# Two of the four squares of the FFN's hidden layer move from VectorE to ScalarE, and the instruction orders change with them

## The edit

`hidden_squares` for blocks 2 and 3 leaves VectorE's list and becomes an activation with `Square` on ScalarE, with the same waits and the same semaphore. In tile 0 the two come behind the four gelus and a table load; in tile 1 each comes right behind its gelu. All engines' lists are put in another order, over the whole kernel; the calls themselves, and the number of `stay_warm`, stay what they were. The core of the diff (of the reordered calls, those around the FFN):

```diff
 # GpSimd
             hidden_squares(0, 0)
             hidden_squares(0, 1)
+            add_input(1)
             hidden_sum(0)
             ffn_input(0)
...
 # TensorE
             ffn_up(0, 0)
             ffn_up(0, 1)
-            chunk_front(15)
+            project_out(12)
             ffn_up(0, 2)
             ffn_up(0, 3)
             chunk_back(14)
-            project_out(12)
             ffn_down(0, 0)
             ffn_down(0, 1)
+            chunk_front(15)
+            turn_y(13)
             ffn_sums(0, 0)
             ffn_sums(0, 1)
-            turn_y(13)
             ffn_down(0, 2)
...
             ffn_up(1, 2)
+            ffn_up(1, 3)
             ffn_down(1, 0)
-            ffn_up(1, 3)
-            stay_warm(flat4(p_diff), G)
             ffn_down(1, 1)
-            stay_warm(flat4(p_diff), G)
             ffn_down(1, 2)
-            ffn_down(1, 3)
             ffn_sums(1, 0)
             ffn_sums(1, 1)
             keys(1, 1)
-            stay_warm(flat4(p_diff), G)
+            ffn_down(1, 3)
...
 # ScalarE
+            def hidden_squares(t, b_):
+
+                act.wait_ge(hid_ready, t * FB + b_ + 1)
+                if b_ == 2:
+                    at(act, hss_full, 2 * t)
+                    if t == 0:
+                        act.wait_ge(down_tern, 1)
+                f(hsq[:, b_, :], hid[:, b_, :], ACT.Square).then_inc(hsq2_ready, 1)
+
...
             gelu(0, 0)
             gelu(0, 1)
-            squares(12)
-            squares(13)
             gelu(0, 2)
             gelu(0, 3)
             tables("natural_log_exp")
+            hidden_squares(0, 2)
             gated_rstd(12)
+            hidden_squares(0, 3)
...
             gelu(1, 2)
+            hidden_squares(1, 2)
             gelu(1, 3)
-            values_leave(0)
+            hidden_squares(1, 3)
             tables("natural_log_exp")
             key_weights(1, 0)
+            values_leave(0)
             hidden_root(1)
...
 # VectorE
-            def hidden_squares(t, b_):
-
-                dve.wait_ge(hid_ready, t * FB + b_ + 1)
-                if b_ == 2:
-                    at(dve, hss_full, 2 * t)
-                    if t == 0:
-                        dve.wait_ge(down_tern, 1)
-                v.tensor_tensor(hsq[:, b_, :], hid[:, b_, :], hid[:, b_, :], ALU.mult).then_inc(hsq2_ready, 1)
-
...
+            residual(12)
+            hidden_sum(0)
             chunk_front(15)
-            hidden_squares(0, 2)
-            hidden_squares(0, 3)
-            hidden_sum(0)
-            residual(12)
...
+            clip_weights(0, 0)
             ffn_norm(1)
+            take_own(0)
+            clip_weights(0, 1)
             ffn_low(1)
-            clip_weights(0, 0)
-            clip_weights(0, 1)
-            hidden_squares(1, 2)
-            hidden_squares(1, 3)
             hidden_sum(1)
             ffn_out(1)
             clip_weights(1, 0)
+            x2_norm(1)
             clip_weights(1, 1)
-            x2_norm(1)
-            take_own(0)
             clip_weights(2, 0)
-            clip_weights(2, 1)
```

More of the change, by code:

```diff
@@ L424, in _ @@
             steps(1)
+            gated_wout(0)
             steps(2)
             steps(3)
-            gated_wout(0)
+            gated_wout(1)
             carried_taps(0)
-            gated_wout(1)
+            masked(0)
             decayed(0)
-            masked(0)
+            decayed(1)
             masked(1)
+            masked(2)
             fade(1)
-            decayed(1)
+            decayed(2)
             steps(4)
             steps(5)
-            masked(2)
-            decayed(2)
+            fade(2)
+            steps(6)
+            decayed(3)
             masked(3)
-            steps(6)
-            fade(2)
             fade(3)
-            decayed(3)
+            masked(4)
+            fade(4)
+            steps(7)
             decayed(4)
-            fade(4)
-            masked(4)
             decayed(5)
@@ L449, in _ @@
             fade(5)
-            steps(7)
-            fade(6)
             masked(6)
             decayed(6)
+            fade(6)
             steps(8)
+            add_input(0)
             decayed(7)
             fade(7)
+            masked(7)
+            carried_taps(1)
             steps(9)
-            add_input(0)
-            masked(7)
             steps(10)
             steps(11)
-            carried_taps(1)
             masked(8)
@@ L467, in _ @@
             fade(9)
+            fade(10)
             masked(10)
-            add_input(1)
             decayed(10)
-            fade(10)
             decayed(11)
             steps(12)
+            steps(13)
             masked(11)
             fade(11)
-            steps(13)
             steps(14)
+            fade(12)
             masked(12)
-            steps(15)
-            fade(12)
             decayed(12)
             decayed(13)
+            steps(15)
             masked(13)
             masked(14)
+            fade(13)
             decayed(14)
-            fade(13)
             fade(14)
@@ L489, in _ @@
             hidden_squares(0, 1)
+            add_input(1)
             hidden_sum(0)
             ffn_input(0)
+            masked(15)
             fade(15)
-            masked(15)
             decayed(15)
@@ L819, in _ @@
             stay_warm(p_out)
+            stay_warm(p_out)
             project_dt(0)
@@ L834, in _ @@
             stay_warm(p_out)
+            stay_warm(p_out)
             differences(2)
-            stay_warm(p_out)
             project_z(0, 0)
             project_z(0, 1)
-            stay_warm(p_out)
             stay_warm(p_out)
@@ L844, in _ @@
             project_x(1, 2)
+            chunk_back(0)
+            chunk_front(2)
+            project_x(1, 1)
+            turn_y(0)
             project_x(1, 0)
-            chunk_back(0)
-            project_x(1, 1)
-            chunk_front(2)
+            chunk_back(1)
             differences(3)
-            chunk_back(1)
-            turn_y(0)
             chunk_front(3)
+            project_out(0)
             sums(1)
-            project_out(0)
+            chunk_back(2)
             differences(4)
-            chunk_back(2)
             turn_y(1)
             project_z(1, 0)
+            project_z(1, 1)
             project_out(1)
-            project_z(1, 1)
             chunk_front(4)
+            chunk_back(3)
             turn_y(2)
-            chunk_back(3)
+            differences(5)
             project_out(2)
             chunk_front(5)
-            differences(5)
             turn_y(3)
@@ L872, in _ @@
             chunk_back(5)
+            turn_y(4)
+            turn_in(2)
+            differences(7)
             chunk_front(7)
-            turn_in(2)
-            turn_y(4)
-            differences(7)
             project_dt(2)
@@ L879, in _ @@
             project_x(2, 2)
+            turn_y(5)
             chunk_back(6)
             project_x(2, 1)
-            turn_y(5)
             project_x(2, 0)
@@ L886, in _ @@
             project_out(5)
+            chunk_back(7)
             differences(9)
-            mean_weight(1)
-            chunk_back(7)
             turn_y(6)
@@ L894, in _ @@
             project_z(2, 1)
+            turn_y(7)
+            mean_weight(1)
             chunk_front(9)
-            turn_y(7)
             chunk_back(8)
@@ L905, in _ @@
             project_x(3, 0)
+            project_out(8)
+            project_dt(3)
             project_x(3, 1)
-            project_dt(3)
-            project_out(8)
             differences(11)
+            turn_y(9)
             project_x(3, 2)
-            turn_y(9)
             chunk_back(10)
+            project_out(9)
             project_z(3, 0)
             project_z(3, 1)
-            project_out(9)
+            turn_y(10)
             chunk_back(11)
+            project_out(10)
             differences(12)
-            turn_y(10)
             sums(3)
             chunk_front(12)
-            project_out(10)
+            turn_y(11)
             differences(13)
-            turn_y(11)
             chunk_front(13)
@@ L928, in _ @@
             chunk_front(14)
+            turn_y(12)
             differences(15)
-            turn_y(12)
             ffn_turn(0)
@@ L949, in _ @@
             turn_y(14)
+            stay_warm(flat4(p_diff), G)
+            stay_warm(flat4(p_diff), G)
             project_out(14)
+            x2_turn(0)
+            turn_y(15)
             stay_warm(flat4(p_diff), G)
-            x2_turn(0)
-            stay_warm(flat4(p_diff), G)
-            turn_y(15)
             project_out(15)
             keys(0, 0)
-            values_turn(0)
+            stay_warm(flat4(p_diff), G)
+            stay_warm(flat4(p_diff), G)
+            stay_warm(flat4(p_diff), G)
             stay_warm(flat4(p_diff), G)
@@ L960, in _ @@
             keys(0, 1)
+            values_turn(0)
+            stay_warm(flat4(p_diff), G)
             ffn_turn(1)
-            stay_warm(flat4(p_diff), G)
             keys(1, 0)
```

(171 more changed lines are left out.)

## The program it belongs to

```python
x = layernorm(x + mamba2_two_layers(x))            # x: (2, 1024, 128) f32
# the FFN, with ternary weights
def ternary_linear(x, w):                          # w in {-1, 0, 1} by a threshold
    rms = sqrt(sum(x * x, -1)) / sqrt(d)
    return (x / (rms + 1e-8)) @ w.T
h = gelu(ternary_linear(x, w_up))                  # 128 -> 512
x = layernorm(x + ternary_linear(h, w_down))       # 512 -> 128; needs sum(h * h)
x = layernorm(x + time_mix_attention(x))           # RWKV: 1024 channels, K, V, R
x = layernorm(x + mixture_of_experts(x))           # 16 experts, the best 4
```

## Where the time went without the edit

| | us |
|---|---|
| time, median of 3 runs | 199.14 (198.82 to 225.73) |
| time of the profiled execution | 198.88 |
| its span, slowest core | 197.1 |
| PE busy | 184.8 (94%) |
| DVE busy | 157.1 (80%) |
| ACT busy | 128.3 (65%) |
| POOL busy | 89.5 (45%) |
| chain that ended last | PE 48%, DVE 25%, ACT 14% |

### Its profile

How to read it: one execution, slowest core, us unless ns; L and a number is a source line. 1 busy time by engine, 2 the same in 40 slices (tenths; PEclk the granted TensorE clock), 3 DMA queues, 4 the chain that set the end, 5 groups by cost and what they waited for, 6 DMA issues and landing times.

```text
span 197.1 us, 3525 instructions; the slowest of 8 cores (195.1 to 197.1 us)
## 1 busy us (share of the span) xinstructions
PE 184.8 (94%) x1116; PEld 145.8 (74%) x1116; DVE 157.1 (80%) x445; ACT 128.3 (65%) x308; POOL 89.5 (45%) x124
## 2 busy tenths in 40 slices
PE   7899999999999999989999889999999999899990
PEld 3557778878767876777789665888687789787890
DVE  3388388988889899996878875559589999984983
ACT  2277887995889956987694256734667467945431
POOL 5048749565479448559579300870025252200000
PEclk9999999999999999999999999999999999999999
DMA  5699991000000000000000000000000000000000
GB/s 79 169 268 276 276 318 67 0 5 0 0 0 3 2 0 0 5 0 0 0 5 0 0 0 3 0 0 0 3 3 0 0 0 3 0 0 3 0 0 27
DMA packets 3704, 7.47 MB, mean 38 GB/s; under 512 B 1507, under 2 KB 1763, under 8 KB 3559
## 3 DMA queue, kind: packets, MB, share of 16 engines
q1 hardware_dynamic: 3687, 7.26, 13.0%
HBM read 7.12 MB, written 0.13 MB: 37 GB/s over the span
## 4 chain that ended last, share of the span: by engine, by line
PE 48%; DVE 25%; ACT 14%; issue 7%; DMA 3%; SPq 1%; DVEq 0%; ACTq 0%
DVE acc L1567 4%; PE p_diff L576 4%; PE turn L553 4%; DMA x<-in_x 3%; PE p_y L608 3%; ACT L1172 3%; PE turn L718 2%; PE p_out L632 2%; DVE run L1796 2%; PE p_ds L809 2%; DVE w L1809 2%; PE turn L676 2%; PE p_gt L676 2%; PE turn L794 2%; PE p_ds L613 2%
## 5 line engine op out<-in xcount | busy, mean ns | idle before, releaser
L1567 DVE SCALAR_TENSOR_TENSOR acc<-turn,par,acc 128x511 f32<-128x511 f32 (+2 forms) x36 | 25.9, 742 | 2.3 <-ACT acc L1125 1.8
L336 POOL TENSOR_TENSOR mt<-gm,L 128x512 f32<-128x512 f32 x16 | 20.3, 1270 | 10.5 <-ACT L L1138 7.2
L311 POOL TENSOR_TENSOR st<-a,cst 128x512 f32<-128x512 f32 x16 | 16.9, 1062 | 15.0 <-DVE a L1552 12.2
L397 POOL TENSOR_TENSOR w<-run,w 128x512 f32<-128x512 f32 x8 | 10.8, 1349 | 28.0 <-DVE run L1796 28.0
L1172 ACT ACT_TABLE_LOAD x16 | 20.5, 1283 | 0.3
L576 PE MATMUL p_diff<-st,cst 128*128 128x512 f32 x32 | 16.7, 602 | 0.1
L608 PE MATMUL p_y<-xdt,mt 128*128 128x64 f32 x128 | 16.2, 269 | 0.0
L608 PEld LDWEIGHTS p_y<-xdt,mt 128*128 128x128 f32 x128 | 15.5, 192 | 0.2 <-POOL mt L336 0.2
L355 POOL TENSOR_TENSOR faded<-state,decay 128x256 f32<-128x256 f32 x14 | 8.6, 612 | 9.9 <-DVE state L1599 7.3
L632 PE MATMUL p_out<-wout,yT 128*128 128x128 f32 x64 | 10.9, 293 | 2.0 <-ACT yT L1194 1.8
L553 PE MATMUL turn<-u,win 128*128 128x512 f32 x24 | 12.0, 600 | 0.4 <-DVE raw L1540 0.4
(11 more groups left out here) (291 smaller groups left out, 534.6 us busy)
## 6 DMA issues: line engine op xcount, KB each, us to landing
watt<-in_watt SPq DMA_DIRECT2D x1, 1536.0 KB
win<-in_win SPq DMA_DIRECT2D x2, 322.0 KB, 5.3
x<-in_x SPq DMA_DIRECT2D x2, 256.0 KB, 4.4
wvn<-in_wvn SPq DMA_DIRECT2D x1, 512.0 KB
wo<-in_wo SPq DMA_DIRECT2D x1, 512.0 KB
gproj<-in_gproj SPq DMA_DIRECT2D x1, 512.0 KB
uproj<-in_uproj SPq DMA_DIRECT2D x1, 512.0 KB
dproj<-in_dproj SPq DMA_DIRECT2D x1, 512.0 KB
```

The lines of the kernel that those rows point to most:

```text
L311: v.tensor_tensor(st[g % 2][:, :, :], a[n % 2][:, c, :].unsqueeze(2).broadcast_to([P, NH, Q]), tri.unsqueeze(1).broadcast_to([P, NH, Q]), ...
L336: v.tensor_tensor(mt[g % 2][:, :, :], gm[g % 2][:, :].unsqueeze(1).broadcast_to([P, NH, Q]), L[g % 2][:, :, :], ALU.mult).then_inc(mt_read ...
L1567: v.scalar_tensor_tensor(acc[:, j, late:], turns[XBANK[i]][:, 0:TT - late], par[:, l, w:w + 1], acc[:, j, late:], ALU.mult, ALU.add).then_ ...
```

## A guess before measuring

The prediction took TensorE as the bound in the first FFN pass and VectorE from 160 to 175 us. It summed 199.14 - 0.5 (second pass) - 0.6 (earlier clips) = 198.0 us, range 196.0 to 200.0.

## Timing with the edit

The kernel now needs 1.0% less time.

The changed kernel took 197.01 us (median of four runs, 196.91 to 197.22). Against the kernel before the ratio is 0.9896, 95% interval 0.9869 to 0.9923, that is 2.1 us of 199.14. The profiled execution took 197.22 us and its slowest core, core 3, spans 195.4 us; before it was 198.88 and 197.1. All ratios here compare fast executions: in the others (225.73 us in the table before) the cores of one die show a lower granted clock, whatever the kernel.

A forecast was written before the change was run, and what follows sets the result against it.

The forecast's parts named there:

- Pass 1 brings nothing: First FFN pass, 97 to 112 us: TensorE is the bound, VectorE's two squares are off the chain, so no gain expected.
- The term of the second pass, 0.5 us: Second FFN pass: sum of squares ready 0.9 us sooner, last down product behind the sums, residual sum about 0.5 us sooner.
- The term of VectorE's relief, 0.6 us: 160 to 175 us, VectorE the bound: clips of the first blocks start earlier, bringing a further 0.6 us.
- The Mamba part as a risk only: First 112 us: reordered TensorE and VectorE lists hold ready chunks behind late ones, 0.2 us at ten places, giving 200.2 us.

## Afterwards

### Why the prediction had the direction right and only half of the gain

**The main cause.** The kernel before took 199.14 us and the changed one 197.01 (ratio 0.9896), a gain of 2.1 us. It has two main parts of about equal size, and neither is VectorE's freed time. Times below are counted in each core from ScalarE's first convolution copy, so that the cores can be laid over each other.

- 0.82 us lie ahead of the FFN. In the kernel before, one addition of 128x3 in the last convolution took 1.07 us in seven of eight cores, because a GpSimd product began within 0.02 us of it; the new orders set the two apart and it took 0.16 us. With one semaphore wait that lets the addition go first, and nothing else, the seven cores that had lost the tie were 0.85 us faster to the end (198.19 us against 199.12, ratio 0.9977, 0.9952 to 1.0003). So the collision alone is worth this much. In the changed kernel the addition also begins 0.25 us later, and other orders ahead of the FFN, not tried one by one, make up for it.
- 0.73 us come from the second FFN pass (15.82 us before, 15.09 after, from its first copy on ScalarE to its transposed result), by the squares on ScalarE and the new order together. With the squares moved alone the pass took 15.83 us (ratio 1.0003, 0.9969 to 1.0037). With the new orders and the squares back on VectorE it took 15.76 us in four cores and 17.40 in four, as TensorE waited between the sums and in those four its clock fell to half (ratio 1.0013, 0.9982 to 1.0044).
- The rest is 0.19 us between the passes, from a call that was not found, and in three cores of before 0.40 us in the attention, from a second collision.

**The steps that failed.** The prediction added up 0.5 us for the second pass and 0.6 us for clips that VectorE would do earlier. Nothing came of the 0.6 us. The part ahead of the FFN, which gave 0.82 us, stood in the sum at nothing, and was named only as a way to lose time.

**Direction and range.** The prediction was 198.0 us within 196.0 to 200.0, and 197.01 was measured. The sum had 1.1 us of gain, where the measured one is 2.1. That it came this near is in part luck, since more than half of it was put where nothing was gained.

**Pass 1 brings nothing: right for the squares.** With all new orders, and the squares on ScalarE or back on VectorE, the second pass began at the same time to 0.05 us.

**The term of the second pass, 0.5 us: right mechanism, mis-sized, and its condition missed.** The prediction let the sums start 0.9 us sooner and put the last down product behind them. Measured from the pass's first copy, the root came 1.2 us sooner, but the residual sum only 0.35 us, as it then waited 0.93 us for that down product; the transposed result came 0.73 us sooner. The difference between the last two goes with an order on VectorE that was in the diff and not priced: a clip of 0.4 us stood ahead of the second normalisation and now stands behind it. It was not moved by itself, but where the clock stayed up, the stretch from the residual sum to the transposed result took 4.5 us in all three kernels with this order and 4.8 to 5.2 us in those without. With the second pass's orders, the squares and that one wait in the kernel before, the pass took 15.10 us, as in the changed kernel. But the sum took a part for the whole: the squares and the down product moved, without the rest, made the kernel slower (ratio 1.005, 1.0022 to 1.0078). The key product then waited for an exponential behind the values' copies, the down product behind it, and in five of eight cores the clock fell to half.

**The term of VectorE's relief, 0.6 us: wrong.** The prediction took VectorE for the bound from 160 to 175 us and let clips go earlier by what it saved before. In the window from 122 to 134 us VectorE's busy time fell from 7.17 to 3.98 us, but that time turned into idle. VectorE stood for 4.68 us, to 126.33 us, before the addition of the squares, the next call in its list. The next exponential to clip was ready at 128.2 us, and its clip began at 133.12, as it stands behind the residual sum in the list. Nor was VectorE alone the bound later: in the five cores of before without the second collision it waited 0.43 us near 164 us for a product of TensorE. From the transposed result to the last normalisation it took 57.27 us before, in these five cores, and 57.27 us after. The other three took 57.67 us before, for that second collision with GpSimd, in the attention. VectorE in core 5 of the kernel before, with an operation that takes 0.43 us in core 4:

```profile
154.77 1.55 DVE L1779 TENSOR_SCALAR w<-w 128x512 f32<-128x512 f32 x1
```

GpSimd beside it:

```profile
154.76 1.26 POOL L397 TENSOR_TENSOR w<-run,w 128x512 f32<-128x512 f32 x1 [2.17 <-DVE run L1796]
```

And VectorE in core 4:

```profile
154.41 0.43 DVE L1779 TENSOR_SCALAR w<-w 128x512 f32<-128x512 f32 x1
```

**The Mamba part as a risk only: wrong side.** The prediction took its many reorderings as the strongest way to lose time, 0.2 us at ten places (that is 200.0 us, where it wrote 200.2). In sum they brought 0.82 us. The place was to be read ahead of the run: the page of the profile does not show it, but VectorE's timeline has an operation of 128x3 at 1.07 us beside the same form at 0.15 us.

### What to carry to other kernels

Look in the timeline for small VectorE operations that take many times their usual length, and lay GpSimd's timeline beside them: a tie that VectorE lost cost 0.8 us on the chain here, and one wait on the engine with slack took it back. Moving work to an engine with idle time paid here only when its consumer's place in the other lists moved with it: the second FFN pass took 15.83 us with the move alone, 15.76 or 17.40 us with the orders alone, and 15.09 us with both (15.82 before). Where one-column products stand in a TensorE list, see that nothing makes it wait around them, and compare the granted clock of every core, since one core at half the clock sets the time.

### What the runs showed of the hardware that was not expected

- TensorE's clock fell only behind the sums, sixteen products of one column, and in executions in which TensorE waited among or behind them. With the squares back on VectorE all eight cores waited there (1.64 to 1.78 us busy of 2), and in four the granted clock then fell to 0.50 or 0.55 from 130 to 132 us; in the other four it stayed at 1.00. With the squares and the down product moved it was five of eight, with the down product alone one of eight; with only the orders ahead of the FFN changed, one of eight behind the sums of the first pass, among which TensorE had waited 0.1 us. Without a wait, in the changed kernel, it was none in this stretch. That the wait makes the clock fall was not tried by itself, and what decides between cores that waited alike stays open. A fall in the second pass delayed its transposed result by 1.6 us.
- In the attention a VectorE operation of one input (128x512, 0.43 us) took 1.55 us beside a GpSimd product, as the one of two inputs did in the convolution. In core 4 it took 0.43 us, and GpSimd's product 1.56 us for 1.26. The recorded starts, 0.01 us apart with GpSimd ahead in both, don't tell the two cases apart. In every trace in which this tie occurs, the cores with the long VectorE operation need 0.4 us more from the transposed result to the last normalisation.
- The eight cores run alike to 0.1 us over 170 us, but for such ties and for the clock: the cores of one program end 0.4 or 0.8 us apart by which of two engines comes first.
